# A Mamba mixer with a mixture-of-experts tail: slots redrawn, GpSimd's groups changed, chunk 0 projected in four banks and gated during the spreading

## The edit

The slot tables are redrawn. GpSimd takes the groups 0, 2, 3, 5 where it took 0, 2, 4, 5. The output parts, the second norm and the transposes of the finished chunk get tables of their own. Chunk 0's hidden projections go round the four banks of a_p instead of hid_p alone, its eight gates are projected in the first slot of its own pass, alternating between out_p and hid_p and with weights held in the half of gy that is not yet in use, and the x of chunk 1 is loaded ahead of the spreading.

```diff
@@ -31,32 +31,41 @@
 SPARE = 3
 SLOTS = ET * NG
 
-POOL_GROUPS = [(0, 2, 4, 5)] * ET

-PROJECT = [12, 17, 22, 27, 32, 37, 42, 47]
-TAP = [s + 4 for s in PROJECT]
-CONV = [s + 5 for s in PROJECT]
-SILU = [39, 39, 39, 39, 42, 46, 49, 53]
-GATE = [35, 38, 42, 45, 49, 52, 56, 59]
-SILU_GATE = [s + 4 for s in GATE]

-LN1_STATS, LN1_NORM = [1, 1, 2, 2], [4, 4, 5, 5]
-LN1_TURN, LN1_COPY = [4, 7, 7, 10], [7, 10, 10, 13]

-TIMES_DT = {52: (0, 1), 53: (2, 3, 4), 56: (5, 6, 7)}
-TIMES_BC = {54: (0, 1, 2, 3), 55: (4, 5, 6, 7)}
-COPY_BC, COPY_DT = 58, 59
-DT_OF_NEXT = (58, 61, 62, 63)
-DT_OF_UNIT = (2, 5, 6, 7)

-OUT_PARTS = {3: (0, 3), 4: (3, 6), 5: (6, 8)}
+POOL_GROUPS = [(0, 2, 3, 5)] * ET

+PROJECT = [12, 17, 22, 28, 32, 37, 42, 47]
+TAP = [16, 19, 26, 31, 36, 41, 46, 51]
+CONV = [17, 19, 29, 32, 37, 42, 46, 51]
+SILU = [38, 39, 39, 39, 42, 48, 49, 53]
+GATE = [34, 39, 41, 45, 48, 51, 59, 62]
+SILU_GATE = [39, 42, 46, 49, 52, 55, 64, 65]
+FIRST_GATE = [64] * 8
+FIRST_SILU_GATE = [65, 65, 66, 66, 67, 67, 68, 68]

+LN1_STATS, LN1_NORM = [2, 2, 2, 3], [5, 5, 6, 6]
+LN1_TURN, LN1_COPY = [5, 6, 7, 10], [7, 8, 10, 11]

+TIMES_DT = {51: (0, 1), 53: (2, 3), 56: (4,), 57: (5, 6, 7)}
+TIMES_BC = {53: (0,), 54: (1, 2, 3), 56: (4, 5, 6, 7)}
+COPY_BC, COPY_DT = 59, 61
+DT_OF_NEXT = (58, 62, 62, 63)
+DT_OF_UNIT = (0, 3, 3, 7)

+OUT_PARTS = ((0, 3), (3, 6), (6, 8))
+OUT = [[2, 2, 5], [10, 11, 12], [18, 18, 21], [26, 26, 27]]
+FIN_STATS = [7, 14, 24, 33]
+FIN_HAT = [9, 17, 25, 34]
+FIN_ADD = [10, 18, 26, 34]
+FIN_XF = [11, 21, 29, 37]
+XF_TURN = [14, 22, 30, 36]
+XF_COPY = [17, 25, 33, 41]
 
 EARLY = 4
 ROUTE_TURN = [3 * r + 3 for r in range(NCHUNK)]
@@ -187,6 +196,7 @@
         s_wx = sem("w_x_loaded")
         s_w = [sem("wpack0_loaded"), sem("wpack1_loaded")]
         s_wg = [sem("wgate0_loaded"), sem("wgate1_loaded")]
+        s_first = sem("first_gates_loaded")
         s_x = [sem(f"x_in{j}_loaded") for j in range(TT)]
         s_x1 = sem("x1_loaded")
         s_x1_out = sem("x1_stored")
@@ -249,8 +259,23 @@
         def first(ch):
             return isinstance(ch.pair, int) and ch.at(1) == 0
 
+        def gate_slot(ch, q):
+            return FIRST_GATE[q] if first(ch) else GATE[q]
+
+        def silu_slot(ch, q):
+            return FIRST_SILU_GATE[q] if first(ch) else SILU_GATE[q]
+
         def last(ch):
             return isinstance(ch.pair, int) and ch.at(1) == NCHUNK - 1
+
+        def hid_bank(ch, e):
+            return a_p[:, e % (BANKS * GN), :] if first(ch) else hid_p[:]
+
+        def gate_bank(ch, e):
+            return hid_p[:] if first(ch) and e % 2 else out_p[:]
+
+        def gate_weights(ch, e):
+            return gy[:, 1, e, :] if first(ch) else wg[:, e % 2, :]
 
         def out_bank(ch, j):
 
@@ -364,14 +389,16 @@
                     sp.dma_start(par[:], params).then_inc(s_par, 16)
                     for e in range(2):
                         load_pack(e, e, 0)
-                        load_gate(ready, e)
                     sp.dma_start(wx_sb[:], w_x).then_inc(s_wx, 16)
                     sp.dma_start(wdt_sb[:], w_dt).then_inc(s_wdt, 16)
                     sp.dma_start(wout_sb[:], w_out).then_inc(s_const, 16)
                     for e in range(ET):
                         load_pack(e + 2, (e + 2) % ET, e + 1)
-                        if e + 2 < ET:
-                            load_gate(ready, e + 2)
+                        if e == 2:
+                            for q in range(ET):
+                                sp.dma_start(gate_weights(ready, q), wgate[q]).then_inc(s_first, 16)
+                    for j in range(TT):
+                        load_x(ready.next(), j)
                     store_bc(ready)
                     for g in range(NG):
                         spread(ready, g)
@@ -387,13 +414,13 @@
                     return
                 for s in range(SLOTS):
                     if ready is not None:
-                        if s == 0:
+                        if s == 0 and not first(now):
                             for j in range(TT):
                                 load_x(ready, j)
                         for e in range(ET):
                             if s == PROJECT[e] + 3:
                                 load_pack(now.unit(ET + e + 2), (e + 2) % ET, now.unit(ET + e + 1))
-                            if s == (GATE[e - 2] + 3 if e > 1 else 28):
+                            if s == (min(GATE[e - 2] + 3, 59) if e > 1 else 28):
                                 load_gate(ready, e)
                         if s == 60:
                             store_bc(ready)
@@ -401,13 +428,13 @@
                                 spread(ready, g)
                     if done is not None:
                         for j in range(TT):
-                            if s == 8 * j + 8:
+                            if s == FIN_ADD[j] - 2:
                                 load_x1(done, j)
-                            if s == 8 * j + 11:
+                            if s == FIN_ADD[j] + 1:
                                 store_x1(done, j)
-                            if s == 8 * j + 15:
+                            if s == FIN_XF[j] + 2:
                                 store_xf(done, j)
-                            if s == 8 * j + 18:
+                            if s == XF_COPY[j] + 1:
                                 store_xft(done, j)
 
             run_slots(sp, slot)
@@ -571,13 +598,13 @@
                     act.wait_ge(g_dtu, ch.at(ET, at + 1 - ET))
                     act.wait_ge(t_sum, ch.group(at, 1 - ET * NG))
                 at = TAPS - 1 if ch.half else 0
-                ins = nc.scalar.activation(hs_of(ch, e)[:, at:], hid_p[:, at:], ACT.Identity,
+                ins = nc.scalar.activation(hs_of(ch, e)[:, at:], hid_bank(ch, e)[:, at:], ACT.Identity,
                                            scale=par[:, e, TAPS - 1:TAPS], bias=par[:, e, TAPS:TAPS + 1])
                 if ch.half == 0:
                     if e == 0:
 
                         act.wait_ge(v_conv, conv_count(ch, 0, 0))
-                    ins = nc.scalar.activation(edge[:, e, :], hid_p[:, CH - TAPS + 1:CH], ACT.Identity,
+                    ins = nc.scalar.activation(edge[:, e, :], hid_bank(ch, e)[:, CH - TAPS + 1:CH], ACT.Identity,
                                                scale=par[:, e, 0:1], bias=par[:, e, TAPS:TAPS + 1])
                 ins.then_inc(a_tap, 1)
 
@@ -590,7 +617,7 @@
                 if e == 0:
 
                     act.wait_ge(t_out, ch.at(TT, -TT))
-                nc.scalar.activation(gy[:, ch.half, e, :], out_p[:], ACT.Silu).then_inc(a_gs, 1)
+                nc.scalar.activation(gy[:, ch.half, e, :], gate_bank(ch, e), ACT.Silu).then_inc(a_gs, 1)
 
             def bc_copy(ch):
                 act.wait_ge(t_bc, ch.at(1, 1))
@@ -664,8 +691,9 @@
                         xnt_copy(ready, j)
                     for e in range(ET):
                         last_tap(ready, e)
-                        silu_hidden(ready, e)
-                        silu_gate(ready, e)
+                        if e:
+                            silu_hidden(ready, e - 1)
+                    silu_hidden(ready, ET - 1)
                     nc.scalar.preload_act_table_set(EXP_LN_SET)
                     dt_copy(ready)
                     bc_copy(ready)
@@ -686,13 +714,18 @@
                         softplus(now, e + 1)
                     if done is not None:
                         for j in range(TT):
-                            if s == 8 * j + 9:
+                            if s == FIN_HAT[j]:
                                 finish_hat(done, j)
-                            if s == 8 * j + 13:
+                            if s == FIN_XF[j]:
                                 finish_xf(done, j)
-                            if s == 8 * j + 17:
+                            if s == XF_COPY[j]:
                                 xft_copy(done, j)
+                    own = [q for q in range(ET) if s + SLOTS == silu_slot(now, q)]
+                    for q in own:
+                        silu_gate(now, q)
                     if ready is None:
+                        if own:
+                            nc.scalar.preload_act_table_set(EXP_LN_SET)
                         continue
                     for j in range(TT):
                         if s == LN1_NORM[j]:
@@ -707,7 +740,7 @@
                             silu_gate(ready, q)
                         if s == SILU[q]:
                             silu_hidden(ready, q)
-                    if s in SILU or s in SILU_GATE:
+                    if own or s in SILU or s in SILU_GATE:
                         nc.scalar.preload_act_table_set(EXP_LN_SET)
                     if s == COPY_BC:
                         bc_copy(ready)
@@ -728,6 +761,8 @@
                 pe.wait_ge(a_ln1, ch.tile(j + 1))
                 if j == 0:
                     pe.wait_ge(a_dt, ch.at(1, 0))
+                    if now is not None and first(now):
```

(56 more changed lines are left out.)

## What the kernel has to compute

```python
proj = jnp.einsum('blh,he->bel', layernorm(x), W_in)
hidden, gate = jnp.split(proj, 2, axis=1)
x = causal_conv(hidden, conv_kernel, taps=4)
hidden = silu(x + conv_bias)
ssm_p = einsum('ble,ed->bld', hidden.T, W_x)
dt, B, C = split(ssm_p, [128, 128 + 16])
dts = softplus(einsum('blr,re->ble', dt, W_dt) + b_dt)
dA  = exp(dts[..., None] * A)
dBu = dts[..., None] * B * hidden[..., None]
state = dA * state + dBu          # per time step
y = sum_n(state * C)
out = einsum('bel,eh->blh', (y + hidden * D) * silu(gate), W_out)
x = x + layernorm(out)
```

## Where the time went without the edit

| | |
|---|---|
| median of 3 runs | 2999.64 us (2998.81 to 2999.66) |
| the profiled execution | 3001.9 us, its span 3000.3 us |
| TensorE busy over the span | 89% |
| VectorE busy | 72% |
| ScalarE busy | 49% |
| GpSimd busy | 73% |
| GpSimd's dtu products (one for each block and chunk), first to last | 100.5 to 2155.6 us |

### One profiled run, no edit

How to read it: one execution, slowest core, us unless ns; L and a number is a source line. 1 busy time by engine, 2 the same in 40 slices (tenths; PEclk the granted TensorE clock), 3 DMA queues, 4 the chain that set the end, 5 groups by cost and what they waited for, 6 DMA issues and landing times. The chain is left out here.

```text
span 3000.3 us, 27384 instructions
## 1 busy us (share of the span) xinstructions
PE 2660.9 (89%) x6576; PEld 1192.3 (40%) x6576; DVE 2174.8 (72%) x2767; ACT 1460.6 (49%) x2543; POOL 2185.0 (73%) x1270
## 2 busy tenths in 40 slices
PE   7578988989997899899789988988769999999998
PEld 3233333333333333333333333333224445765443
DVE  2398888978978897898889889899824551223666
ACT  3346654765665476567557655655422111221433
POOL 0499988989988898999889899999913661001764
PEclk9799999999998999999999999999889999999999
DMA  3422411131131113112211311210035433887542
GB/s 118 159 97 85 183 39 50 39 131 50 46 113 52 46 43 134 39 50 100 68 50 40 137 38 51 92 64 32 7 137 186 149 122 114 268 267 241 176 127 85
DMA packets 130502, 301.76 MB, mean 101 GB/s; under 512 B 22848, under 2 KB 23104, under 8 KB 125856
## 3 DMA queue, kind: packets, MB, share of 16 engines
q1 hardware_dynamic: 96928, 243.61, 24.5%
q0 software_dynamic: 25088, 39.59, 3.8%
q10 hardware_dynamic: 8320, 16.78, 1.5%
HBM read 243.05 MB, written 101.19 MB: 115 GB/s over the span
## 5 line engine op out<-in xcount | busy, mean ns | idle before, releaser
L453 POOL TENSOR_TENSOR h_buf<-dtu,b_bc 128x1024 f32<-128x1024 f32 x512 | 1196.7, 2360 | 13.6 <-POOL dtu L443 7.5
L810 PE MATMUL y_p<-h_buf,ident 128*128 128x512 f32 x2048 | 1007.0, 625 | 98.5 <-POOL h_buf L466 93.9
L635 ACT ACTIVATE a_p<-dts,par 128x512 f32<-128x512 f32 x1024 | 662.9, 681 | 706.9 <-DVE h_buf L967 503.3
L466 POOL TENSOR_TENSOR h_buf<-h_buf,c_bc 128x1024 f32<-128x1024 f32 x256 | 603.6, 2358 | 81.4 <-DVE h_buf L956 71.2
L810 PEld LDWEIGHTS y_p<-h_buf,ident 128*128 128x128 f32 x2048 | 398.8, 200 | 640.0 <-issue 454.2
L956 DVE TENSOR_TENSOR_SCAN a_p<-a_p,state,h_buf 128x512 f32<-128x512 f32 x256 | 314.3, 1273 | 45.1 <-ACT a_p L635 36.9
L956 DVE TENSOR_TENSOR_SCAN h_buf<-a_p,state,h_buf 128x512 f32<-128x512 f32 x256 | 311.7, 1266 | 35.0 <-POOL h_buf L453 13.9
L956 DVE TENSOR_TENSOR_SCAN a_p<-a_p,h_buf 128x512 f32<-128x512 f32 x256 | 299.1, 1214 | 46.8 <-ACT a_p L635 41.6
L967 DVE TENSOR_TENSOR h_buf<-a_p,c_bc 128x1024 f32<-128x1024 f32 x256 | 311.7, 1218 | 3.3
L956 DVE TENSOR_TENSOR_SCAN h_buf<-a_p,h_buf 128x512 f32<-128x512 f32 x256 | 295.9, 1204 | 22.8 <-POOL h_buf L453 15.1
L750 PE MATMUL hid_p<-xnt,wp 128*128 128x512 f32 x512 | 255.5, 626 | 59.2 <-DVE edge L930 33.0
(11 more groups left out here) (166 smaller groups left out, 3044.5 us busy)
## 6 DMA issues: line engine op xcount, KB each, us to landing
b_bc<-bc_scratch SPq DMA_DIRECT2D x64, 512.0 KB, 7.1
c_bc<-bc_scratch SPq DMA_DIRECT2D x64, 512.0 KB, 6.5
we<-in_wexp SPq DMA_DIRECT2D x32, 1024.0 KB, 7.0
wp<-in_wpack SPq DMA_DIRECT2D x66, 256.0 KB, 2.7
wg<-in_wgate SPq DMA_DIRECT2D x64, 256.0 KB, 2.7
xe_scratch<-xft ACTq DMA_DIRECT2D x8, 2048.0 KB, 7.8
xe<-xe_scratch SPq DMA_DIRECT2D x32, 512.0 KB, 3.8
ye_scratch<-yo POOLq DMA_DIRECT2D x32, 512.0 KB, 7.3
```

The source lines that it names most:

```text
L453: nc.gpsimd.tensor_tensor(h_buf[:, g % RING], dtu[:, e % 2, :].unsqueeze(1).to_broadcast((P, GN, CH)), b_bc[:, g * GN:(g + 1) * GN, :], AL ...
L466: nc.gpsimd.tensor_tensor(h_buf[:, g % RING], h_buf[:, g % RING], c_bc[:, g * GN:(g + 1) * GN, :], ALU.mult).then_inc(g_cp, 1)
L635: nc.scalar.activation(bank_of(g, k), dts[:, e % 2, :], ACT.Exp, scale=a_neg[:, e, n:n + 1]).then_inc(a_exp, 1)
L810: mm = nc.tensor.matmul(y_p[:], ident[:], h_buf[:, g % RING, k, :], start=False, stop=(g == NG - 1 and k == GN - 1))
```

## On the chip

The kernel now needs 4.8% less time.

| | before | after |
|---|---|---|
| median | 2999.22 us (4 runs, 2997.18 to 2999.66) | 2856.49 us (4 runs, 2851.49 to 2856.78) |
| profiled execution, its span | 3001.9, 3000.3 us | 2851.49, 2849.8 us |
| ratio | | 0.9521, 95% interval 0.9505 to 0.9538 |

The kernel is 142.7 us faster, 4.8%. The page of the kernel after, engines first: busy time, share of the span, instructions.

A forecast was written before the change was run, and what follows sets the result against it. The mixer was taken as bounded by TensorE in the opening and by a nearly balanced GpSimd and VectorE loop in the eight chunk passes; 22 + 12 + 25 = 59 us off gave 2941 us, range 2908 to 2972 us.

The forecast's parts named there:

- The opening: Chunk 0's channel blocks on TensorE: moving the gates out saves 28.8 us, gives back about 4 and 3 us, net 22 us.
- The spreading: Before chunk 0's first block: loading x earlier ends VectorE's 15.38 us wait; gates now lie here; net 12 us.
- The part that was said to be hidden: In the spreading: most of 28.8 us of gates on TensorE, as eight h_buf slots let GpSimd continue about 38 us.
- The passes: Chunk passes: earlier softplus mostly ends dts waits, about 7 us a chunk, part returning as scan waits; 3.5 a chunk, 25 us.
- The way to the other side: Redrawn slots make convolutions, projections and decays collide, 6 us a chunk over seven chunks: 3008 us; slower by over 0.2%: 0.06.

## Looking back

### Why the prediction had the sign right and the size wrong

The forecast was 2941 us with a range of 2908 to 2972 us; 2856.49 us was measured. Direction and places were right, the gain was 142.7 us in the place of 59. In what follows a pass is the scan of one chunk of 512 tokens, in eight blocks of eight slots; while it runs, the next chunk is made ready and the last one is finished. The decays are ScalarE's exponentials, dts is the result of the softplus, and the dtu products, with which a block starts, are GpSimd's.

**The opening: right, its closeness partly luck.** It was said that moving chunk 0's gates out saves 28.8 us and gives back 4 us for the last convolution and 3 us for a late weight, 22 net. The opening became 21.8 us shorter, with waits of 3.94 and 3.35 us. Terms that were not in the sum cancelled. Matmuls at a lower granted clock behind the two waits cost 2.8 and 3.1 us; eight waits of 0.50 us for VectorE went, 4.0 us, and so did the slow first projection (5.60 where the others took 3.67 us). In the eight other kernels with the same opening it took 76.3 to 81.7 us, which is 18.8 to 24.2 us less than before.

**The spreading: the wait right, the size too high.** It was said that VectorE's 15.38 us wait for the next x goes, and that the gates, then in this stretch, cost a little of that, 12 us net. The wait is gone, but with the new opening alone the first block became only 3.5 us shorter: ScalarE loads tables around the gate SiLUs ahead of the decays, and VectorE waited up to 9.81 us for decays in one place. The part that was said to be hidden was: TensorE was at the gates until 110 us, 31 us behind the first dtu product, and GpSimd did not wait for its state sums in this block. (It was said that eight slots let GpSimd go on for about 38 us. Its own work over eight slots is 29.6 us by the means of its groups, and with its waits this block took 39.3 us.) In the full change the first block is 8.2 us shorter, with the redrawn places of the chunk being made ready. With every table and group put back and only the new opening left, the kernel took 2968.65 us, so both terms together were worth some 28 to 31 us against the 34 forecast.

**The passes: the step that failed.** "I estimate 3.5 us a chunk, 25 us over seven chunks." The traces show 118 us over seven passes, 16.8 us a chunk. The forecast priced one of the moves, the earlier softplus chain that ends GpSimd's 15 us of waits for dts in two passes. That move alone, added to the new opening, brought 18.8 us (2949.87 us), close to the 25 of the estimate. The other redrawn tables and GpSimd's groups were put at nothing as a gain, and GpSimd's larger waits, 37 to 39 us in two passes for VectorE's scans, were taken to stay, since VectorE is almost as full. That was the fault. VectorE was busy for 461 of 531 us over two passes, 87%, so it could have kept up; it stood still for TensorE and ScalarE: 21.6 us for decays, 15.1 us for the last state sum of a block, 7.6 us for the output projection, now 2.0, 5.8 and 0.3 us. The loop was called one of GpSimd and VectorE, and TensorE, busy for 472 of the same 531 us, was left out. After the change VectorE is busy for 460 of 492 us, 93%, and GpSimd's waits for scans are 11.9 us.

**The main cause.** The kernel's passes were held up by the order of work in TensorE's, ScalarE's and VectorE's lists, and the redrawn tables took 39 us of idle time out of two passes without taking out any work of VectorE or GpSimd. With every table and group put back the kernel took 2968.65 us, so 112 of the 142.7 us are theirs. It adds up from several places, and no single one carries it:

- The earlier dt projection, softplus and dts sum of the next block (the lead), added to the new opening: 18.8 us.
- The new places for the finished chunk, on top: 29.1 us (2920.80 us). VectorE's wait for the output projection fell from 14.7 to 1.3 us over two passes, and in the pass of chunk 4 blocks 2 and 4 from 32.0 and 34.4 to 31.0 and 32.1 us.
- GpSimd's groups and the places of the chunk being made ready, together: the last 64.3 us, from 2920.80 to 2856.49 us. With the groups alone put back the kernel took 2881.02 us, with the places of the chunk being made ready alone put back 2910.05 us, so the two are worth 24.5 and 53.6 us beside each other and 10.8 and 39.8 us without each other.
- Of the places of the chunk being made ready, the slots of the dt and B/C products account for 27.7 us (with these two alone put back, 2884.15 us). They stood in front of block 6's last state sum, VectorE waited up to 6.7 us for that sum with its scans behind, and the last block of a pass took about 34 us in the place of 30.

The parts don't add: taking only the lead back cost 62.6 us (2919.12 us) where giving it alone brought 18.8. Some 23 us of the 62.6 are block 5 of six passes, where TensorE, with a transpose of the finished chunk next in its list, waited up to 8.1 us for dts in front of the state sums, and VectorE then up to 6.2 us for the sums; the rest of the difference is not explained. The Trainium skill, in "PSUM — Partial Sum Buffer", section "Engine vs sequencer instructions", says that the queues of ScalarE, VectorE and GpSimd are strictly first in, first out and that TensorE's matmuls run in program order. By that rule a wait placed early in a list delays all behind it, and the traces agree: VectorE stood still for 6.83 us, in the kernel before, in front of scans that needed nothing of the sum.

**The way to the other side** that was named, redrawn slots in each other's way at 6 us a chunk, did not come about with all tables together. Such collisions do exist where the tables do not match: the 23 us of block 5 with the lead alone taken back are one.

What stays open: why groups 2 and 3 beside each other suit better than 4 and 5 (24.5 us; the traces show only that TensorE then waits 7.8 in the place of 20.4 us for GpSimd's products with C), and which of the other tables of the chunk being made ready carry the remaining 25.9 us (2910.05 less 2884.15 us). The projection of the last two gates moved late was tried, with the lead and the old places of everything else, and brought 4.6 us (2945.26 us), within what the runs scatter; the others were not tried one by one.

### What to carry to other kernels

Where engines are each under 90% busy and take turns waiting, the room is the idle time of the fullest one, here GpSimd with 59 us in two passes, and not only the one wait that an edit names: sum up its idle time, and ask for every table entry which wait it moves. Here 39 of the 59 us went. Look for a long block in a regular loop (34.9 us beside 30.2 us), find the wait that ends it, and read on the releasing engine's timeline what stands ahead of the piece that was waited for. The Trainium skill, in "Perfetto Trace Analysis", section "Optimization Strategy", gives this as the way to go about the most-contended engine, to find its gaps and what releases them; here that led to the products in slots 51 to 57. Price tables that were drawn together by adding them step by step as well as by taking each one back: for the place of the dts work the two differed by a factor of three, 18.8 and 62.6 us.

### What the runs showed of the hardware that was not expected

TensorE's granted clock was 0.72 in the dt products of the opening, just after TensorE had waited 3.94 us for VectorE and 3.35 us for a weight, and sixteen matmuls took 9.88 us; the same sixteen took 7.11 us at 1.00 when they came after a gate projection and a wait of 0.50 us. In two further kernels with the same opening and the same wait of 3.94 us the clock of that stretch was 0.81, and they took 8.80 us. The next sixteen matmuls ran at 1.00 again. Over two passes TensorE's granted clock was 0.96 before and 0.99 after, and its busy time for the same 1090 matmuls 472.20 and 461.68 us: shorter waits for TensorE went with a higher clock, but no run here separates what that brought.
